# Two bias vectors of the setup: raw weights stationary, one moving column

**Profile.** One profiled execution on the slowest core, in us unless ns is written; L12 is line 12 of the kernel. 1 busy time (PEld: TensorE's weight loads), 2 busy tenths in 40 slices (PEclk: granted clock), 3 DMA queues, 4 the chain that ended last, 5 costly groups with the idle time before them and its releaser, 6 DMA issues.

```text
span 2445.7 us, 30936 instructions
## 1 busy us (share of the span) xinstructions
PE 2385.4 (98%) x10756; PEld 1958.7 (80%) x10756; DVE 1479.9 (61%) x2670; ACT 945.3 (39%) x1531; POOL 517.1 (21%) x573
## 2 busy tenths in 40 slices
PE   7899999999999999999999999999999999999997
PEld 6578888888888887788888888888788888888885
DVE  5779999889999888576666666666431121122121
ACT  4444444444444444333433433433432222222221
POOL 1122112212112211244344344343110110011011
PEclk9999999999999999999999999999999999999999
DMA  5811111111111113422222222222220110111011
GB/s 201 276 29 57 62 51 42 42 42 54 63 51 42 42 43 108 167 87 87 103 86 86 103 86 86 103 86 93 102 53 1 34 34 19 15 34 31 3 18 18
DMA packets 86042, 167.53 MB, mean 69 GB/s; under 512 B 11713, under 2 KB 12201, under 8 KB 85983
## 3 DMA queue, kind: packets, MB, share of 16 engines
q1 hardware_dynamic: 76254, 141.53, 17.0%
q0 software_dynamic: 9728, 25.24, 4.5%
HBM read 97.17 MB, written 66.27 MB: 67 GB/s over the span
## 4 chain that ended last, share of the span: by engine, by line
PE 86%; DVE 3%; ACT 3%; issue 2%; DMA 0%; POOL 0%; ACTq 0%; SPq 0%; POOLq 0%; DVEq 0%
PE ffn_acc L821 41%; PE ffn_up L223 39%; PE ffn_side L223 4%; PE ffn_side L829 2%; DVE a_ta L1149 1%; DVE a_tb L1145 1%; ACT a_zs L1028 1%; ACT tokens L1021 1%; DVE ffn_xTl L870 1%; ACT ffn_xTh L851 0%; ACT ffn_up L839 0%; PE ffn_side L1399 0%; DMA a_zn<-zlo 0%; ACT ffn_hidh L845 0%; ACT spectra L194 0%
## 5 line engine op out<-in xcount | busy, mean ns | idle before, releaser
L821 PE MATMUL ffn_acc<-weights,ffn_hidh 128*128 128x512 f32 x2560 | 877.8, 392 | 1.0 <-DVE weights L200 1.0
L856 DVE TENSOR_TENSOR ffn_hidl<-ffn_up,ffn_hidh 128x512 fp32r<-128x512 f32 x384 | 263.3, 686 | 714.4 <-ACT ffn_hidh L845 714.3
L821 PEld LDWEIGHTS ffn_acc<-weights,ffn_hidh 128*128 128x128 f32 x2560 | 480.8, 188 | 99.3 <-DVE weights L200 1.4
L223 PE MATMUL ffn_up<-ffn_xTh,spectra 128*128 128x512 f32 x1536 | 518.4, 392 | 7.6 <-DVE ffn_hidl L856 4.7
L223 PE MATMUL ffn_up<-ffn_xTh,weights 128*128 128x512 f32 x1536 | 517.6, 391 | 0.0
L845 ACT ACTIVATE ffn_hidh<-ffn_up 128x512 fp32r<-128x512 f32 x384 | 229.7, 598 | 620.5 <-PE ffn_acc L821 617.9
L223 PE MATMUL ffn_up<-ffn_xTl,spectra 128*128 128x512 f32 x1024 | 399.7, 390 | 0.0
L821 PE MATMUL ffn_acc<-weights,ffn_hidl 128*128 128x512 f32 x1024 | 398.8, 389 | 0.0
L223 PEld LDWEIGHTS ffn_up<-ffn_xTh,spectra 128*128 128x128 f32 x1536 | 288.4, 189 | 68.0 <-DVE ffn_hidl L856 5.1
L223 PEld LDWEIGHTS ffn_up<-ffn_xTh,weights 128*128 128x128 f32 x1536 | 289.9, 189 | 61.8
L1149 DVE TENSOR_TENSOR a_ta<-a_ta,a_tb 128x512 f32<-128x512 f32 x288 | 229.1, 796 | 2.2
(11 more groups left out here) (152 smaller groups left out, 2636.6 us busy)
## 6 DMA issues: line engine op xcount, KB each, us to landing
y_mid<-tokens SPq DMA_DIRECT2D x32, 512.0 KB, 3.0
tokens<-y_mid SPq DMA_DIRECT2D x16, 1024.0 KB, 7.6
b_x<-in_x SPq DMA_DIRECT2D x16, 1024.0 KB, 5.5
out<-rk_u SPq DMA_DIRECT2D x16, 1024.0 KB, 4.2
tokens<-in_x SPq DMA_DIRECT2D x30, 512.0 KB, 7.1
tokens<-rows_by_rank SPq DMA_DIRECT2D x16, 512.0 KB, 4.3
weights_raw<-in_W SPq DMA_DIRECT2D x4, 1024.0 KB, 13.8
weights_raw<-in_W SPq DMA_DIRECT2D x8, 512.0 KB, 6.6
```

The lines of the kernel that those rows point to most:

```text
L223: op = pe.matmul(out, a, b, start=(n == 0), stop=(last and n == len(pairs) - 1))
L821: last = pe.matmul(self.acc[t][:, :], a, b, start=(f == 0 and n == 0), stop=(f == self.nf - 1 and n == 2), skip_group_check=True)
L856: self.nc.vector.tensor_tensor(self.hid[1][:, f % 2, :], self.up[f % 2][:, :], self.hid[0][:, f % 2, :].bitcast(F32), ALU.subtract)\
```

**Timings so far.**

| | before |
|---|---|
| time, median of 3 runs | 2446.22 us (2444.56 to 2446.91) |
| the profiled execution: its time / its span | 2447.48 us / 2445.7 us |
| TensorE busy, share of the span | 2385.4 us, 98% |
| VectorE busy | 1479.9 us, 61% |
| ScalarE busy | 945.3 us, 39% |
| chain that ended last, TensorE's share | 86% |
| mean granted TensorE clock | 0.992 |

**Task.**

```python
def _ffn(x, g, be, W1, b1, W2, b2):
    y = _layernorm(x, g, be)          # ... * g + be
    y = silu(y @ W1 + b1)             # W1: 512 x 1024
    return y @ W2 + b2 + x
...
xr = _ffn(x, g1, be1, W1a, b1a, W1b, b1b)
y = _ffn(xr * dcwhz, g2, be2, W2a, b2a, W2b, b2b)
```

**Modification.** The function `bias_chunk` gives way to `bias_columns`: each block of 128 x 128 raw weights is stationary, one column of `be` moves, and the result is one column of the bias vector in PSUM. The row copies by VectorE and `bias_to_column` are gone. VectorE adds the loaded bias straight from PSUM. For W1a the four chunks are taken in two halves (chunks 0 and 1, then 2 and 3, one bank each), and the two partial columns are added one after the other.

```diff
-def bias_chunk(pe, out, raw, beta, k):
-    for h in range(2):
-        last = pe.matmul(out[h][0:1, :], beta[:, k:k + 1], raw[:, h * 512:(h + 1) * 512],
-                         start=(k == 0), stop=(k == KC - 1), skip_group_check=True)
+def bias_columns(pe, out, raw, beta):
+    for f in range(NF):
+        for n, k in enumerate(raw):
+            last = pe.matmul(out[:, f:f + 1], raw[k][:, f * P:(f + 1) * P], beta[:, k:k + 1],
+                             start=(n == 0), stop=(n == len(raw) - 1), skip_group_check=True)
     return last
...
 (VectorE)
-            copy_bias(0, bps)
-            for k in range(KC):
-                dve.wait_ge(s_b, KC + k + 1)
-                m_w1.split_lo(dve, k)
-            copy_bias(1, zps)
             dve.wait_ge(s_bcols, 48)
             dve.wait_ge(s_bcol, 1)
             nc.vector.tensor_tensor(b_b1[:, :], bps[0][:, 0:NF], b_cols[2][:, :], ALU.add).then_inc(s_b_b1, 1)
+            for h in range(2):
+                dve.wait_ge(s_bcol, h + 2)
+                nc.vector.tensor_tensor(b1[:, :], zps[h][:, 0:NF], (b1 if h else b1c)[:, :], ALU.add).then_inc(s_bout, 1)
+                dve.wait_ge(s_bout, h + 1)
+                for k in (2 * h, 2 * h + 1):
+                    m_w1.split_lo(dve, k)
             for f in range(4):
                 m_w2.split_lo(dve, f, 4 + f)
-            dve.wait_ge(s_bcol, 2)
-            nc.vector.tensor_tensor(b1[:, :], zps[0][:, 0:NF], b1c[:, :], ALU.add).then_inc(s_bout, 1)
...
 (TensorE)
             for k in range(KC):
                 pe.wait_ge(s_w2a[k], 16)
-                bias_chunk(pe, bps, w2a[k], b_cols[1], k).then_inc(s_b, 1)
+            bias_columns(pe, bps[0], dict(enumerate(w2a)), b_cols[1]).then_inc(s_bcol, 1)
             for n in range(RG, 2 * NP):
                 spectrum(n)
...
-            for k in range(KC):
-                m_w1.loaded(pe, k)
-                bias_chunk(pe, zps, m_w1.raw[:, k], be1c, k).then_inc(s_b, 1)
-            bias_to_column(0, bps[0])
-            bias_to_column(1, zps[0])
+            for h in range(2):
+                m_w1.loaded(pe, 2 * h)
+                bias_columns(pe, zps[h], {k: m_w1.raw[:, k] for k in (2 * h, 2 * h + 1)}, be1c).then_inc(s_bcol, 1)
```

More of the change, by code:

```diff
@@ L359, in setup @@
         s_zst = [sem(f"z_stored{n}") for n in range(RZ)]
-        s_b, s_brow = sem("bias_chunk_done"), sem("bias_row_copied")
-        s_bcol, s_bout = sem("bias_column_done"), sem("bias_done")
+        s_bcol, s_bout = sem("bias_columns_done"), sem("bias_done")
         assert nc.sbuf_base <= nc.sbuf_top - 1 * NT * D * 4
@@ L709, in spectrum @@
                     .then_inc(s_spec, 1)
[L711 to L717, removed]
             pe.wait_ge(m_wp1.s_lo, 1)
```

**Forecast.** VectorE, whose last addition ends at 116.65 us, was taken to close the setup. About 1 us from its waits and 2.5 us per vector from the clock, less some taken back, gave +4.3 us: 2450.5 us, between 2445.5 and 2455.

**Effect.** The kernel needs nearly the same time, 0.16% more.

The changed kernel took 2449.22 us (median of 22 runs, 2446.37 to 2452.23), the kernel before 2445.05 us (median of 22 runs, 2443.53 to 2447.48). The ratio is 1.0016 with a 95% interval of 1.0009 to 1.0022: slower by 4.2 us, within 0.2%.

What follows compares the result with a forecast made beforehand.

Steps and rivals of the forecast that it cites:

- The price of a pass: TensorE, bias products in the setup: 0.12 us per pass as in the old turn, 64 passes some 7.8 us per vector.
- The first vector 0.8 us longer: TensorE, setup: the first vector's products get 0.8 us longer; the spectra behind absorb most, since they wait for VectorE anyway.
- Without the clock 1 us later: VectorE, end of setup: waits for halves of the second vector's products end it about 117.6 us, 1 us later.
- The clock falls in both stretches: TensorE, both vectors: products of one column count for little, so the granted clock may fall in each stretch.
- a last third of its passes at half speed: TensorE, each vector: with the clock fallen, the last third of passes takes twice as long, about 2.5 us per vector.
- Given back later: After the clock falls: waits between the stretches and later waits for the first loads take some back; no size given.
- The way to the other side: Setup, not slower: clock holds, passes cheaper than the turn's, VectorE ends 2 us earlier, 2444.5 us; no separate chance given.

**Why the prediction was right.**

**The main cause.** The change turns the products for two bias vectors round: be2 with W2a (the first vector) and, behind some spectrum products, be1 with W1a (the second). It costs 4.2 us (2449.22 against 2445.05 us) because a run of products with one moving column lets TensorE's granted clock fall to 0.50, 1.2 GHz, although weight loads keep the engine busy without a gap. Shown directly: with 128 copies of the column moving, and passes, loads and order left as they were, the clock stayed up but for the first half microsecond of the second stretch, the two stretches took 7.30 and 7.57 us in place of 9.23 and 11.45 us, and the kernel took 2445.84 us, 0.9997 of the kernel before (0.9988 to 1.0006). At most 1.5 us of loss is left there.

**The price of a pass, 0.12 us, read from the old turn: right.** The turn is the set of 16 passes that made a row into columns. It loaded 128 columns with one row of data and moved one column; the new products load 128 full rows. With the clock held at 1.00 the 64 passes took 7.30 us, 0.114 us each. The Trainium skill, "TensorE: Matmul & The Clock Gate", section "LDWEIGHTS (loading the stationary operand)", says that a load's time goes by the columns and not by the rows of data; the trace agrees, with 187 ns as the median of the old loads of one row and 191 ns as the median of the loads of 128 rows in the first vector with the clock held.

**The first vector 0.8 us longer, most of it taken up by the spectra behind it: wrong.** With 128 copies moving it took only 0.27 us longer than the rows, yet the second vector started 15.46 us after it in place of 13.68 us. The spectra took up nothing, because VectorE, for which they wait, was late itself: it began the low parts of W1b 10.19 us after the start of the first vector in place of 9.02 us. This was so in all three kernels with columns in the first vector (10.10 to 10.19 us) and not in the two with rows (9.02 us each). In the three, the slowest of the loads that feed the spectra landed 7.8 us after its issue, in the two 6.6 us. Why it lands later is not shown; the clock is not the cause, for with 128 copies it was at 1.00 throughout that time.

**Without the clock 1 us later, along VectorE's waits: right in kind, a little high.** With the clock held, from the start of the second vector to VectorE's last setup operation it was 12.70 us, against 12.09 us before: 0.6 us. With the lateness ahead of it the setup was 2.4 us longer than before in the profiled executions; in the total no difference was measured.

**The clock falls in both stretches: right, and the sign of it was in the rows of before.** Right behind the two turns, whose passes moved one column each, the granted clock was 0.51 (116 to 117 us), one window after a window with PE and PEld fully busy. TensorE had also waited 0.69 us between the turns, so these rows were a sign and no proof. A busy share of 1.00 did not mean that the clock was safe.

**How much it costs: the terms were mis-sized, the sum was not, and that is luck.** The prediction gave each vector a last third of its passes at half speed, 2.5 us. Against the run with 128 copies moving, the first vector lost 9.23 - 7.30 = 1.9 us and the second 11.45 - 7.57 = 3.9 us, since the clock fell early in the second. In all the setup grew by 6.9 us, against about 6 us in the sum (1 us and twice 2.5 us), most of it behind the start of the second vector (4.5 us), where VectorE waits for TensorE and everything else waits for VectorE. With columns for the first vector alone the kernel took 1.9 us more than before by the medians (2.4 us by the ratio), part of it from a turn that ran at the low clock at the end of the setup; with columns for the second vector alone it took 4.1 us more (3.4 us by the ratio). That the forecast of +4.3 us lies so near the 4.2 us measured comes from errors of the terms that made up for each other.

**Given back later: right that something comes back, wrong where.** The prediction put it on the waits for the first loads. These hardly changed (6.45 us in place of 6.68 us from the last issue to landing). It came back in the first twelve products of the first network, which took 3.68 us in place of 5.07 us, because the later start put more of them behind the clock's return to 2.4 GHz: in both executions it was 0.50 from 132 to 133 us and above 0.9 from 133 to 134 us, and the twelve products began at 128.20 us before and at 131.35 us after. These are one execution of each kernel; that the clock returns there every time is not shown.

**The way to the other side fell too.** It needed a clock that holds and a pass cheaper than in the turn, for 2444.5 us. With the clock held a pass cost about the turn's price (0.114 us against 0.12 us), and the time came only level with before (0.9997 of it): the copies that the change removes freed no time at the end of the setup, since VectorE still waits for the products of each half before it may overwrite the raw weights.

**What to carry to other kernels.**

When a product is turned round so that the large operand is stationary and a single column moves, count the weight loads first, and then look at the clock in the profile around the nearest stretch of such products: full PE and PEld rows do not keep it up. Where the turned form is wanted, moving copies of the column may be the cure: here 128 copies made the passes no slower and left at most 1.5 us of a loss of 4.2 us. And removing work of an engine can bring nothing when that engine, right behind it, waits for a longer chain elsewhere.

**What the runs showed of the hardware that was not expected.**

128 moving float32 columns were not slower than one, but faster: 7.30 and 7.57 us for 64 passes against 9.23 and 11.45 us, as the clock stayed up. At clock 1.00 either kind made 20 passes in a window of 2 us, so the extra columns cost nothing that these rows show.

The weight load slows with the clock too: 187 ns at best, 333 ns as the median of a stretch mostly at 0.50, with 11 passes in 2 us in place of about 20.

The Trainium skill, "TensorE: Matmul & The Clock Gate", section "What's actually happening", says that the clock is set by how busy the engine has been. Read with the profile's busy rows the trace does not agree: PE and PEld both showed 2.00 us of 2.00 us while the clock fell from 1.00 to 0.50. The measurement decides, so these rows are not to be taken for the busy time that the section means.
